# The load of the adapter's second factor waits for the gathers of K

## The chip, the cores and the metric

The program runs on the 8 cores of one Trainium2 chip. Every core works on one batch row and exchanges nothing with the others. The metric is the device time in microseconds of the slowest core. A core has five engines with queues of their own: TensorE (PE), VectorE (DVE), ScalarE (ACT), GpSimd (POOL) and SyncE (SP), which only issues transfers. All transfers of a core run on the same 16 DMA engines, whoever issues them; the profile shows SP's as queue q1 (hardware) and POOL's as q0 (software).

## The reference, cut to what matters

Each batch row `x` (128 tokens, 512 wide) passes an adapter matrix that is chosen by an id, a causal attention with 32 heads, and a second attention over a paged cache; an FFN with two low-rank adapters closes the chain.

```python
x = x + attn(x @ weight[adapter_id].T, wq, wk, wv, wo)                # phase 1
# phase 2: cached attention, 8 groups of 4 query heads, 512 cached keys + 128 new
q, k, v = rope(rmsnorm(x @ Wq.T)), rope(rmsnorm(x @ Wk.T)), x @ Wv.T
k_all = concat(k_cache[block_table], k); v_all = concat(v_cache[block_table], v)
o = softmax(q @ k_all.T * SCALE, masked past cache_seqlens) @ v_all @ Wo.T
# FFN with low-rank adapters
A_eff, B_eff = einsum(gate, lora_A), einsum(gate, lora_B)             # gate picks among 16
y = o @ kernel + bias + (o @ A_eff.T) @ B_eff.T + (o @ A_shared.T) @ B_shared.T
return x + y
```

The adapter's second factor is `lora_B`, 16 adapters of 32 rows by 512 columns: 1 MB, of which the gate keeps one adapter.

## The kernel before

The program writes an order by hand for each engine: `sync_program`, `pool_program`, `vector_program`, `scalar_program` and `tensor_program` are five lists of instructions, and semaphores (`ev(name)`) are all that ties them together. An instruction that waits holds up everything behind it on its engine.

**Phase 1** ends on TensorE with `out1T` (L1208), the output projection of the first attention. Behind it stand, in this order: `cached_kT(0)` (L1321), which transposes the cached keys of group 0 out of `k_raw` and waits for all four gathers of K (`ld_k` at 64); `proj_first` (L1263), the first projection of phase 2; `factor_aT` (L1231); `q2T_first` (L1309); `factor_b` (L1240), which reads `lb` and waits for `ld_lb`; `new_kT` (L1329); and the scores and projections of the first groups (L1356 to L1360, L1284). Only `factor_b` reads `lb`. Its tile is `kern`, which later takes the FFN's kernel, so the profile calls the load `kern<-in_lora_b`.

**Loads.** SP issues four small loads and then, once the second piece of the adapter matrix is there, the phase 1 weight in four pieces (`wa`), `la`, the weight of group 1 (`w_raw`), `wo1`, the weight of group 0, and `lb`. After these it waits for POOL's `newton` step (`po_nr_x` at 2) before the weight of group 2. POOL gathers K by four indirect transfers (`gather_keys`, L325) once the last piece of `wa` has landed, 512 KB each, 128 rows of 4 KB. It then computes one low half of a weight, waits for all of K, and gathers V in the same way; then come `newton(0)` and more low halves (L361).

**Splitting.** Phase 2 multiplies in pairs of a high and a low part. ScalarE and VectorE make the high parts of a weight (L967, L568), POOL and, for two pieces of group 1, VectorE (L573) the low ones. TensorE's projection of group 1 (L1284) waits for those.

Of the kernel before, what the change touches and what calls it, by code (L numbers as in the profile page):

```python
# [16 lines left out]
C = D // P  # L17
# [53 lines left out]
def build_program(nc, I, out):  # L71
    ctx = ExitStack()
    with ctx:
# [103 lines left out]
        def ev(name):  # L177
            if name not in sem_of:
                sem_of[name] = ctx.enter_context(nc.semaphore(name))
            return sem_of[name]  # L180

        def since(e, name, n):
            if n >= 1:
                e.wait_ge(ev(name), n)
# [28 lines left out]
        def pool_lows(g, chunks=C):  # L213

            return C * (g - 1) + chunks - sum((gv, c) < (g, chunks) for gv, c in VECTOR_LOWS)
# [50 lines left out]
        def sync_program(e):  # L266
            def load_weight(g):

                if g == 2:
                    e.wait_ge(ev("pe_q_first"), 2)  # L270
                if g > 2:
                    e.wait_ge(ev("lo_w"), pool_lows(g - 2))
                since(e, "dv_w_low", sum(gv == g - 2 for gv, c in VECTOR_LOWS) and
                      sum(gv <= g - 2 for gv, c in VECTOR_LOWS))
                e.dma_start(w_raw[g % 2][:, :, :], I["w_qkv2"][g, :, :, :]).then_inc(ev(f"ld_w{g % 2}"), 16)

            def load_output_weight(g):

                since(e, "pe_wo2", g - 1)
                e.dma_start(wo2_w[g % 2][:, :, :], I["w_o2"][g, :, :, :]).then_inc(ev(f"ld_wo2_{g % 2}"), 16)  # L280

            e.dma_start(ids[:, :], I["ids"]).then_inc(ev("ld_ids"), 16)
            e.dma_start(xT[:, :, :], I["x_t"]).then_inc(ev("ld_xT"), 16)
            e.dma_start(smalls[:, :], I["smalls"]).then_inc(ev("ld_smalls"), 16)
            e.dma_start(consts[:, :], I["consts"]).then_inc(ev("ld_consts"), 16)

            e.wait_ge(ev("ld_lw1"), 16)
            for c in range(C):
                e.dma_start(wa[:, c, :], I["w_qkv1"][:, c, :]).then_inc(ev(f"ld_wa{c}"), 16)
            e.dma_start(la[:, :, :], I["lora_a"]).then_inc(ev("ld_la"), 16)  # L290
            load_weight(1)
            e.dma_start(wo1[:, :, :], I["w_o1"]).then_inc(ev("ld_wo1"), 16)
            load_weight(0)
            e.dma_start(lb[:, :, :], I["lora_b"]).then_inc(ev("ld_lb"), 16)

            e.wait_ge(ev("po_nr_x"), 2)
            load_weight(2)
            load_output_weight(0)
            e.dma_start(a_eff[:, :, RANK:], I["a_shared"]).then_inc(ev("ld_ffn"), 16)
            e.dma_start(b_eff[RANK:2 * RANK, :], I["b_shared"]).then_inc(ev("ld_ffn"), 16)  # L300
            e.dma_start(b_eff[2 * RANK:, :], I["bias"]).then_inc(ev("ld_ffn"), 16)
            e.wait_ge(ev("pe_factor_b"), 1)
            e.dma_start(kern[:, :, :], I["ffn_kernel"]).then_inc(ev("ld_ffn"), 16)
            for i in range(GROUPS):
                if i + 3 < GROUPS:
                    load_weight(i + 3)
                if i + 1 < GROUPS:
                    load_output_weight(i + 1)
            for half in range(2):
                cols = slice(D // 2 * half, D // 2 * (half + 1))  # L310
                e.wait_ge(ev("dv_y"), half + 1)
                e.dma_start(out[:, cols], y[:, cols]).then_inc(ev("st_y"), 16)
            e.wait_ge(ev("st_y"), 32)
# [1288 lines left out]

        block = ctx.enter_context(nc.Block())
        block.sync(sync_program)
        block.gpsimd(pool_program)
        block.vector(vector_program)
# [69 lines left out]
```

## Time and profile before

| | us |
|---|---|
| median of 3 runs (lowest, highest) | 209.73 (209.43, 210.44) |
| the profiled execution, whole | 211.67 |
| its span on the slowest core, 2 | 209.9 |
| spans of the eight cores | 206.6 to 209.9 |
| TensorE busy on core 2 (93% of the span) | 195.1 |
| share of DMA in the chain that ended last | 18% |

Times in rows are microseconds from the start of a core's span. A timeline row gives start and duration, engine, line, operation, output and input, the count, and in brackets how long the engine was idle before it and what ended that. A window row gives for each engine its busy time and the number of instructions, then the granted TensorE clock as a share of 2.4 GHz (0.50 is the lower level of 1.2 GHz), the busy share of the DMA engines and what they moved in GB/s. The chain that ended last is followed back from the last instruction, at each step to what released it.

### The profile page before, as it was taken

The numbers are of one execution on the slowest core, as the hardware profiler recorded it, in microseconds if no ns is written. First come the engines' busy times: TensorE is split into PE (matmuls) and PEld (weight loads), VectorE is DVE, ScalarE is ACT, GpSimd is POOL, SyncE is SP. The second block draws the span as 40 slices with busy tenths as digits, with TensorE's granted clock in tenths as the row PEclk, the third lists the DMA queues.
The fourth block names the chain that finished last, engine by engine and source line by source line (L and its number), as shares of the span: only waits on it lengthen the run. The fifth ranks groups of instructions, "written<-read, shape, count | busy, mean of one in ns | idle before, by whom it ended". The sixth has DMA issues, their size and how long they took to land.

```text
span 209.9 us, 3544 instructions; the slowest of 8 cores (206.6 to 209.9 us)
## 1 busy us (share of the span) xinstructions
PE 195.1 (93%) x1105; PEld 153.8 (73%) x1105; DVE 147.8 (70%) x390; ACT 119.2 (57%) x354; POOL 102.9 (49%) x125
## 2 busy tenths in 40 slices
PE   7679999849969799999999999999999999999994
PEld 6468454648749568679968968986996887786993
DVE  1722598304798779978799889877879998677541
ACT  2221899211528577945865785785577578664500
POOL 4602500324430878399089459818927963670000
PEclk9999999975999999999999999999999999999999
DMA  5989999928699970741814435172300500510001
GB/s 81 206 206 309 322 347 312 337 102 263 155 290 307 315 292 10 299 147 56 293 20 191 148 152 200 21 285 72 128 0 3 200 0 0 156 50 0 0 3 50
DMA packets 6388, 33.19 MB, mean 158 GB/s; under 512 B 1345, under 2 KB 1857, under 8 KB 3810
## 3 DMA queue, kind: packets, MB, share of 16 engines
q1 hardware_dynamic: 4898, 27.72, 40.1%
q0 software_dynamic: 1472, 5.24, 9.0%
q8 instruction: 9, 0.15, 0.3%
q14 instruction: 9, 0.07, 0.1%
HBM read 32.70 MB, written 0.26 MB: 157 GB/s over the span
## 4 chain that ended last, share of the span: by engine, by line
PE 68%; DMA 18%; DVE 5%; POOL 3%; ACT 3%; issue 2%; SPq 1%; DVEq 0%; ACTq 0%; POOLq 0%
PE bank L1412 12%; DMA k_raw<-in_k_rows,rows 10%; PE pair L1428 10%; PE bank L1375 6%; DMA wa<-in_w_qkv 4%; PE pair L1360 4%; PE pair L1356 4%; PE pair L1357 4%; PE pair L1375 3%; PE bank L1284 2%; PE bank L1263 2%; PE bank L1285 2%; PE bank L1288 2%; PE pair L1321 2%; DMA lw<-in_adapters,rows 2%
## 5 line engine op out<-in xcount | busy, mean ns | idle before, releaser
L361 POOL TENSOR_TENSOR wg_l<-w_raw,wg_h 128x768 fp32r<-128x768 f32 x26 | 47.7, 1864 | 15.1 <-ACT wg_h L967 13.3
L973 ACT ACTIVATE prob<-prob,stats 128x640 f32<-128x640 f32 x32 | 26.6, 832 | 14.6 <-DVE stats L661 14.6
L661 DVE CUSTOM_DVE_ANT_0 prob<-pair,key_mask,stats 128x640 f32<-128x640 f32 x32 | 28.0, 876 | 6.0 <-PE pair L1360 6.0
L388 POOL TENSOR_TENSOR qk<-qk,qk_sin 128x512 f32<-128x512 f32 x7 | 8.9, 1278 | 28.3 <-DVE qk_sin L589 28.2
L1428 PE MATMUL pair<-wo_w,OT 128*128 128x512 f32 x48 | 21.6, 592 | 0.0
L1356 PE MATMUL pair<-KT_h,QT_h 128*128 128x320 f32 x64 | 20.6, 321 | 0.5 <-DVE QT_l L640 0.5
L1360 PE MATMUL pair<-KT_h,QT_l 128*128 128x320 f32 x64 | 19.9, 310 | 0.2 <-DVE QT_l L635 0.2
L1357 PE MATMUL pair<-KT_l,QT_h 128*128 128x320 f32 x64 | 19.8, 309 | 0.0
L673 DVE TENSOR_SCALAR prob<-prob,stats 128x640 f32<-128x640 f32 (+2 forms) x33 | 18.3, 579 | 0.3
L981 ACT ACTIVATE PT_h<-bank 128x512 fp32r<-128x512 f32 x26 | 15.4, 598 | 5.4 <-PE bank L1375 5.4
L680 DVE TENSOR_TENSOR PT_l<-bank,PT_h 128x512 fp32r<-128x512 f32 x26 | 17.2, 681 | 1.8 <-ACT PT_h L981 1.8
L398 POOL TENSOR_TENSOR V_l<-v_raw,V_h 128x512 fp32r<-128x512 f32 x8 | 11.7, 1459 | 12.2 <-ACT V_h L961 12.2
L1375 PE MATMUL bank<-consts,prob 128*128 128x128 f32 x104 | 15.4, 273 | 0.1
L1428 PEld LDWEIGHTS pair<-wo_w,OT 128*128 128x128 f32 x48 | 8.7, 190 | 8.6 <-issue 8.6
L1356 PEld LDWEIGHTS pair<-KT_h,QT_h 128*128 128x128 f32 x64 | 12.1, 188 | 2.3 <-DVE QT_l L640 1.0
L1375 PEld LDWEIGHTS bank<-consts,prob 128*128 128x128 f32 x104 | 12.4, 140 | 1.6 <-issue 0.3
L868 ACT ACTIVATE p<-p,nm 128x128 f32<-128x128 f32 x32 | 12.3, 386 | 0.9 <-DVE nm L514 0.9
L1412 PE MATMUL bank<-PT_h,V_h 128*128 128x512 f32 x28 | 12.9, 459 | 0.0
L1357 PEld LDWEIGHTS pair<-KT_l,QT_h 128*128 128x128 f32 x64 | 12.0, 188 | 0.8 <-issue 0.2
L1284 PE MATMUL bank<-wg_h,xT_h 128*128 128x512 f32 x28 | 11.2, 402 | 1.4 <-DVE wg_l L573 1.4
L1360 PEld LDWEIGHTS pair<-KT_h,QT_l 128*128 128x128 f32 x64 | 12.0, 188 | 0.4 <-DVE QT_l L635 0.4
L1412 PE MATMUL bank<-PT_l,V_h 128*128 128x512 f32 x28 | 11.2, 400 | 0.0
(229 smaller groups left out, 508.3 us busy)
## 6 DMA issues: line engine op xcount, KB each, us to landing
w_raw<-in_w_qkv SPq DMA_DIRECT2D x8, 1536.0 KB, 7.9
wo_w<-in_w_o SPq DMA_DIRECT2D x8, 1024.0 KB, 5.3
wa<-in_w_qkv SPq DMA_DIRECT2D x4, 384.0 KB, 6.7
la<-in_lora_a SPq DMA_DIRECT2D x1, 1024.0 KB, 11.5
wo<-in_w_o SPq DMA_DIRECT2D x1, 1024.0 KB, 20.1
kern<-in_lora_b SPq DMA_DIRECT2D x1, 1024.0 KB, 30.3
kern<-in_ffn_kernel SPq DMA_DIRECT2D x1, 1024.0 KB
xT<-in_x_t SPq DMA_DIRECT2D x1, 256.0 KB, 4.4
```

The source lines that it names most:

```text
L361: e.tensor_tensor(lo, raw, f32(hi), ALU.subtract).then_inc(ev("lo_w"), 1)
L661: e.tensor_tensor_reduce(out=prob[:, h, :].rearrange("p (a k) -> p a k", a=2), in0=pair[h % 2][:, :, 0:KEYS // 2], in1=key_mask[:, :].rear ...
L673: e.tensor_scalar(out=prob[:, h, keys], in0=prob[:, h, keys], scalar1=inv2[:, h:h + 1], scalar2=None, op0=ALU.mult).then_inc(ev("dv_norm"), 1)
L680: e.tensor_tensor(lo, pT2_bank(i, c), f32(hi), ALU.subtract)\
L973: e.activation(prob[:, h, :], prob[:, h, :], ACT.Exp, bias=nm2[:, h:h + 1], scale=-1.0, accum_out=sum2[:, h:h + 1]).then_inc(ev("ac_exp2"), 1)
L981: e.activation(pT2_parts(i, c)[0], pT2_bank(i, c), ACT.Copy).then_inc(ev("ac_pt"), 1)
L1356: e.matmul(o, QT_h[:, hc], KT_h[:, ks2], start=True, stop=False)
L1357: e.matmul(o, QT_h[:, hc], KT_l[:, ks2], start=False, stop=False)
L1360: last = e.matmul(o, QT_l[:, hc], KT_h[:, ks2], start=False, stop=True)
L1375: last = e.transpose(t[:, P * h:P * (h + 1)], prob[:, h, P * c:P * (c + 1)], ident)
L1412: last = e.matmul(b5, v, p, start=(c == 0 and m == 0), stop=(c == KC - 1 and m == 2))
L1428: last = e.matmul(wo2_bank(i), OT[:, P * h:P * (h + 1)], wo2_w[i % 2][:, h, :], start=(h == 0), stop=(h == R2 - 1))
```

## The change

SP gets one more wait. It stands ahead of the load of `lb` and lets it go only when all four gathers of K have landed (each adds 16 to `ld_k`, C is 4).

```diff
             load_weight(1)
             e.dma_start(wo1[:, :, :], I["w_o1"]).then_inc(ev("ld_wo1"), 16)
             load_weight(0)
+            e.wait_ge(ev("ld_k"), 16 * C)
             e.dma_start(lb[:, :, :], I["lora_b"]).then_inc(ev("ld_lb"), 16)
 
             e.wait_ge(ev("po_nr_x"), 2)
             load_weight(2)
```

On SP's queue, after the loads of `wo1` and of group 0's weight, the difference is this (`kern` is the tile of `lb`, the row behind it the weight of group 2):

```order
 L292 DMA wo<-in_w_o 128x2048
 L275 DMA w_raw<-in_w_qkv 128x3072
-L294 DMA kern<-in_lora_b 128x2048
+L295 DMA kern<-in_lora_b 128x2048 [waits ld_k]
 L275 DMA w_raw<-in_w_qkv 128x3072 [waits pe_q_first,po_nr_x]
 L280 DMA wo_w<-in_w_o 128x2048
```

Nothing changes its place; the load of `lb` has a wait that it did not have, and its line and all later ones are one higher. The other four engines have the same lists as before.

## Rows read from the trace of the kernel before

**Rows 1.** The page's slices: GB/s moved in 40 slices of 5.25 us.
```profile
GB/s 81 206 206 309 322 347 312 337 102 263 155 290 307 315 292 10 299 147 56 293 20 191 148 152 200 21 285 72 128 0 3 200 0 0 156 50 0 0 3 50
```

**Rows 2.** The chain that ended last, core 2: start, duration, what.
```profile
23.34 22.02 DMA k_raw<-in_k_rows,rows
```

**Rows 3.** Timeline of TensorE on core 2, from the end of phase 1.
```profile
40.72 1.95 PE L1208 MATMUL pair<-on,wo 128*128 128x128 f32 x16
45.40 1.12 PE L1321 MATMUL pair<-consts,k_raw 128*128 128x128 f32 x4 [2.72 <-DMA k_raw<-in_k_rows,rows]
...
55.20 1.06 PE L1240 MATMUL bank<-kern,gate_diag 128*32 128x512 f32 x8
...
60.51 0.50 PE L1284 MATMUL bank<-wg_h,xT_h 128*128 128x512 f32 x1 [1.44 <-DVE wg_l L573]
```

**Rows 4.** Windows of core 2: PE, PEld, DVE, ACT, POOL, then clock, DMA, GB/s.
```profile
44.00:45.00 1.00, 0.00 (x0) 0.00 (x0) 0.00 (x0) 0.00 (x0) 0.00 (x0) 0.82 0.08 33
...
50.00:51.00 1.00, 1.00 (x4) 0.73 (x4) 0.00 (x0) 0.00 (x0) 0.30 (x1) 0.50 1.05 332
```

**Rows 5.** Timeline of SP on core 2: the load of lb and the next one.
```profile
14.27 0.64 SPq L294 DMA_DIRECT2D kern<-in_lora_b  x1
55.87 0.33 SPq L275 DMA_DIRECT2D w_raw<-in_w_qkv  x1
```

**Rows 6.** Timeline of POOL on core 2: gathers of K and V, a low half.
```profile
19.57 0.98 POOL L325 DMA_INDIRECT k_raw<-in_k_rows,rows  x1 [9.87 <-DMA wa<-in_w_qkv]
...
45.61 0.96 POOL L325 DMA_INDIRECT v_raw<-in_v_rows,rows  x1 [6.19 <-DMA k_raw<-in_k_rows,rows]
...
57.70 1.93 POOL L361 TENSOR_TENSOR wg_l<-w_raw,wg_h 128x768 fp32r<-128x768 f32 x1
```

**Rows 7.** DMA issues of core 2: count, KB each, median us from issue to landing.
```profile
wo_w<-in_w_o SPq DMA_DIRECT2D x8, 1024.0 KB, 5.3
...
kern<-in_lora_b SPq DMA_DIRECT2D x1, 1024.0 KB, 30.3
```

**Rows 8.** The tile k_raw on core 2: its four gathers, issue to landing.
```profile
DMA to landing us min/median/max: 11.9/18.2/22.0
```

**Rows 9.** Timeline of TensorE on core 5.
```profile
45.51 0.66 PE L1321 MATMUL pair<-consts,k_raw 128*128 128x128 f32 x4 [1.22 <-DMA k_raw<-in_k_rows,rows]
...
52.34 1.06 PE L1240 MATMUL bank<-kern,gate_diag 128*32 128x512 f32 x8
```

**Rows 10.** Timeline of TensorE on core 3.
```profile
45.28 0.66 PE L1321 MATMUL pair<-consts,k_raw 128*128 128x128 f32 x4 [1.08 <-DMA k_raw<-in_k_rows,rows]
...
52.11 1.06 PE L1240 MATMUL bank<-kern,gate_diag 128*32 128x512 f32 x8
...
57.42 0.50 PE L1284 MATMUL bank<-wg_h,xT_h 128*128 128x512 f32 x1 [1.46 <-DVE wg_l L573]
```

**Rows 11.** Timeline of TensorE on core 7.
```profile
45.66 0.66 PE L1321 MATMUL pair<-consts,k_raw 128*128 128x128 f32 x4 [2.62 <-DMA k_raw<-in_k_rows,rows]
...
54.18 1.06 PE L1240 MATMUL bank<-kern,gate_diag 128*32 128x512 f32 x8
```

**Rows 12.** A window of core 3, columns as in rows 4.
```profile
61.00:62.00 1.00, 1.00 (x6) 1.00 (x5) 0.79 (x3) 0.25 (x1) 0.00 (x0) 0.50 1.07 385
```

**Rows 13.** Spans of cores and their mean granted clock.
```profile
core 2: 209.9 us, clock 0.984
core 3: 208.2 us, clock 0.984
...
core 5: 206.9 us, clock 0.992
...
core 7: 208.8 us, clock 0.984
```

**Rows 14.** Timeline of DVE on core 2: the low half that TensorE awaits.
```profile
57.87 2.58 DVE L573 TENSOR_TENSOR wg_l<-w_raw,wg_h 128x768 fp32r<-128x768 f32 x1
```

## Prediction

> **What bounds the kernel now.** I read the chain that ended last first. One transfer stands out in it: the last of the four gathers of K holds the end of the program for 22.02 us and lands at 23.34 + 22.02 = 45.36 [rows 2]. Then TensorE's order on core 2, the slowest: it ends the output projection of phase 1, idles 2.72 us, and starts the transposes of K (L1321) at 45.40 [rows 3]. So K arrives later than its first reader can run, which was free at 45.40 - 2.72 = 42.68. Third, the windows of the same stretch: the granted clock is down to 0.82 in the last microsecond of that idle time and stands at 0.50, the lower level of 1.2 GHz, at 50 to 51 [rows 4]. The wait is paid twice, as idle time and as slow matmuls after it.
>
> The other cores price the second part. From L1321 to the factor_b matmuls (L1240) core 2 takes 55.20 - 45.40 = 9.80 us [rows 3] and core 7 54.18 - 45.66 = 8.52 [rows 11]; both had waited over 2.6 us. Core 5, after 1.22 us, takes 52.34 - 45.51 = 6.83 [rows 9], and core 3, after 1.08 us, the same 6.83 [rows 10]. So 6.83 us is this stretch at full clock, and the fallen clock costs 1.69 us on core 7 and 2.97 on core 2. Behind L1240 the cores are alike: span less start of L1240 is 209.9 - 55.20 = 154.7 on core 2, 154.6 on core 5 and 154.6 on core 7 [rows 3, 9, 11, 13].
>
> **The new wait and its queue.** The edit adds one wait on SP and moves one DMA of 1024 KB, lb, from 14.27 [rows 5] to the landing of K. What is queued behind it on SP is the weight of group 2, which already waits for POOL's newton step until 55.87 [rows 5]. With K at 42 to 45 the new wait is over long before, so SP's later issues keep their releasers; cost zero. No instruction moves on any engine. POOL waits for the same semaphore as before and starts the gathers of V then, at 45.61 now [rows 6]; they move with K.
>
> **When K lands.** From 15 to 42 us the core moves 309 to 347 GB/s in each slice [rows 1]: the DMA engines are full, and lb lands at 14.27 + 30.3 = 44.6, beside K's last part [rows 5, 7]. Taking out 1.05 MB at 312 to 347 GB/s gives 3.0 to 3.4 us; K then lands at about 45.4 - 3.2 = 42.2. The other end is no gain, if the gathers run at a pace of their own. Taking the least landing time of 11.9 us for the first gather, it lands at 19.57 + 11.9 = 31.5 [rows 6, 8]; three more (1.57 MB) follow in 13.9 us, 113 GB/s, about 35% of the whole. But the V gathers, with nothing beside them, run at 332 GB/s [rows 4]. So K was held back by the shared engines, and I take 42.2. The value hardly decides: at any landing before 44.2 the late cores below wait for nothing.
>
> **What the wait gives back.** With K at 42.2 core 2 starts L1321 at 42.68, loses no clock, and its L1240 stands at 42.68 + 6.83 = 49.5: 2.72 + 2.97 = 5.7 us earlier, a span of 204.2. But the program's time is that of the slowest core, and others come out of phase 1 later. Core 5 was free at 45.51 - 1.22 = 44.29 [rows 9], core 3 at 45.28 - 1.08 = 44.20 [rows 10]; core 1 is of their kind. They gain only their own short waits: core 5 goes from 206.9 to 205.7 [rows 9, 13] and becomes the slowest. The span falls from 209.9 to 205.7, by 4.2 us, not by 5.7.
>
> **What the late load may cost.** lb is read by L1240 alone. Now it lands 55.20 - 44.6 = 10.6 us early on core 2, and that cover goes. Lower bound of its new landing: 1024 KB loads take 5.3 us [rows 7], so 42.2 + 5.3 = 47.5. Upper bound: it ends last of lb and V together, 3.15 MB at 325 GB/s = 9.7 us, plus what a load takes beyond its bytes, 5.3 - 1.05/0.325 = 2.1: 54.0. Between, if queues share as before, where K had 35% and SP's loads the other 65%, or 212 GB/s: 42.2 + 2.1 + 1.05/0.212 = 49.3. I take this, since it is the row with the same two queues at work. TensorE wants lb at 49.5 on core 2 and at 44.29 + 6.83 = 51.1 on core 5: nothing is lost.
>
> There is a reserve, too. Behind L1240 TensorE idles 1.44 us for the second low half of a weight (L573) [rows 3], and that DVE instruction takes 2.58 us from 57.87 [rows 14] beside POOL's L361, which runs from 57.70 to 59.63 [rows 6] and hangs on ScalarE's squares, not on lb. A factor_b up to 1.4 us late is absorbed there. So lb costs nothing up to 52.5 on core 5, and on core 2 too, which has 205.7 - 204.2 = 1.5 us in hand.
>
> The Trainium skill has a rule that speaks against this edit: "DMA: Bandwidth & Descriptors", section "Rules for kernel authors", says to issue a transfer early and wait for it late, so that its cost lies beside compute. By that rule the load should stay where it was, and what it would cost here is the late lb, a rival below; for K itself the rule holds, and both cannot be early on full engines.
>
> **The rivals.**
> (a) The clock falls later instead. On core 3 it did: the K wait cost it no clock, but after the 1.46 us idle for L573 the granted clock is 0.50 at 61 to 62 [rows 10, 12]; span less L1240 is 208.2 - 52.11 = 156.1 [rows 10, 13], 1.5 us more than elsewhere. Core 5, the same in all else, kept its clock. The cores that lost their clock at K did not lose it again, but after the edit all eight come to L573 as 1, 3 and 5 do now, so one of three is the only sample. If one of the late cores pays it, the span is 205.7 + 1.5 = 207.2. The Trainium skill, "TensorE: Matmul & The Clock Gate", Part 1, says that the activity window runs free of the kernel's start; the difference between cores 3 and 5 agrees with it.
> (b) lb comes too late. It needs a landing after 52.5. At 55, past the upper bound, core 5 waits 3.9 us, of which 2.4 is not absorbed, and the idle time is longer than the 2.72 behind which core 2's clock fell; at 2.97 us for that the span is 205.7 + 2.4 + 3.0 = 211.1, slower than now. Against it: V's first packets cannot start sooner than lb's, as both wait for K.
> (c) The gathers keep their pace of 113 GB/s and K still lands at 45.4: then nothing changes. The V rate speaks against it.
>
> **How the numbers follow.** The profiled execution took 211.67 us, 1.77 around its span of 209.9; the median is 209.73. Core 2's long stretch at the low clock (9.80 against 8.52) is 1.3 us of that difference of 1.94, and the next slowest core, 7, has 208.8 [rows 13]. Two ways to carry 205.7 over: 205.7 + 1.77 = 207.5; or from core 7, 209.73 - (208.8 - 205.7) = 206.6. The middle is 207.1, my forecast, chance 0.46; its own range is 205.4 (the whole 4.2 off the median) to 207.9. Rival (a) gives 207.1 + 1.5 = 208.6, chance 0.31. A lb between 52.5 and 54 gives about 208, chance 0.05. Rival (c) gives 209.7, chance 0.10. Rival (b) gives 209.73 + 1.2 = 210.9, chance 0.08 with all that I don't see. Half a per cent, 1.05 us, is about what a measurement of this kernel can tell from no change, so the border is 208.7. Faster: 0.46 + 0.05 + 0.19 of (a) = 0.70. Same: 0.12 of (a) + 0.10 = 0.22. Slower: 0.08. The range, 205.4 to 209.5, holds the forecast, (a) and the small case; it leaves out (b) and most of (c).
>
> **What would show it.** Right: the last K gather lands at 41.5 to 43, no core waits for it over half a microsecond, and L1321 to L1240 is 6.8 us on every core at a clock of 1.00; lb lands at 48 to 51; the slowest core is one of those latest out of phase 1. Wrong: K lands at 45 again (then (c)); TensorE waits for lb over 1.4 us before L1240 (then (b)); a clock of 0.50 behind the wait for L573 on the slowest core means (a).

## The result and the profile after

| | before, us | after, us |
|---|---|---|
| median (lowest, highest) of comparable runs | 209.67 (209.43, 210.44), 4 runs | 207.36 (206.98, 208.10), 4 runs |
| the profiled execution, whole | 211.67 | 208.10 |
| its span on the slowest core | 209.9 (core 2) | 206.3 (core 1) |
| spans of the eight cores | 206.6 to 209.9 | 202.4 to 206.3 |

The ratio of the two is 0.9888 with a 95% interval of 0.985 to 0.9925: 1.1% faster, some 2.3 us. Some executions of either kernel ran at a granted clock of 0.81 to 0.94 through long stretches on one or both dies (of the changed kernel 1 of 5 here and all 8 on another chip, where it was 2 of 11 of the kernel before) and are left out above; where an experiment had no others, its whole time is not compared and its rows are read from cores or stretches at full clock, and the cause is not settled.

The page of the changed kernel, answering to [rows 1]:

```profile
GB/s 105 181 211 348 311 342 342 211 253 302 306 300 351 319 33 133 173 203 46 262 70 137 250 55 205 91 218 95 108 0 3 203 0 0 130 79 0 3 0 51
...
PE 75%; ACT 7%; DVE 5%; issue 5%; DMA 4%; SPq 1%; POOL 1%; DVEq 0%; ACTq 0%; POOLq 0%
```

A slice is 5.16 us. In the eighth, 36 to 41 us, the traffic already falls to 211 GB/s, where it stood at 337 before; in the ninth it is 253 instead of 102 [rows 1]. The bytes are the same, 1 MB of them comes later. Of the chain that ended last, transfers are 4% instead of 18%, and what is left of them is the phase 1 weight: K is out of the chain [rows 2].

The tile `k_raw` on core 1, issue to landing, which answers to [rows 8]:

```profile
DMA to landing us min/median/max: 11.3/16.1/17.3
```

The timeline of TensorE on core 1, now the slowest, and of SP's queue there (start, duration, engine, instruction, in brackets the idle time before it):

```profile
41.80 1.95 PE L1209 MATMUL pair<-on,wo 128*128 128x128 f32 x16
43.59 0.60 PE L1322 MATMUL pair<-consts,k_raw 128*128 128x128 f32 x4
...
50.37 1.07 PE L1241 MATMUL bank<-kern,gate_diag 128*32 128x512 f32 x8
...
55.68 0.50 PE L1285 MATMUL bank<-wg_h,xT_h 128*128 128x512 f32 x1 [1.47 <-DVE wg_l L574]
...
63.48 0.60 PE L1376 MATMUL bank<-consts,prob 128*128 128x128 f32 x4
```
```profile
41.21 0.33 SPq L295 DMA_DIRECT2D kern<-in_lora_b  x1
...
51.04 0.33 SPq L275 DMA_DIRECT2D w_raw<-in_w_qkv  x1
```

The longest gather took 22.0 us on core 2 before [rows 8] and takes 17.3 here. K has landed by 41.21, where SP lets `lb` go, and TensorE reaches the transposes of K (L1322) at 43.59 without a wait. From there to `factor_b` (L1241) it is 50.37 - 43.59 = 6.78 us; on all eight cores this stretch is 6.77 to 6.82, where core 2 took 9.80 and core 7 8.52 [rows 3, 11]. SP's next load, the weight of group 2, leaves 51.04 - 50.37 = 0.67 us behind the start of `factor_b`, as on core 2 before (55.87 - 55.20) [rows 3, 5].

Core 2, the slowest before, stands for the cores that keep their clock; the row of GpSimd is the first gather of V, which starts when all of K is there:

```profile
42.55 0.60 PE L1322 MATMUL pair<-consts,k_raw 128*128 128x128 f32 x4
...
49.33 1.06 PE L1241 MATMUL bank<-kern,gate_diag 128*32 128x512 f32 x8
...
54.64 0.50 PE L1285 MATMUL bank<-wg_h,xT_h 128*128 128x512 f32 x1 [1.45 <-DVE wg_l L574]
...
61.05 0.60 PE L1376 MATMUL bank<-consts,prob 128*128 128x128 f32 x4
```
```profile
41.57 0.96 POOL L326 DMA_INDIRECT v_raw<-in_v_rows,rows  x1 [2.12 <-DMA k_raw<-in_k_rows,rows]
```

Core 2's `factor_b` stands 55.20 - 49.33 = 5.87 us earlier than in [rows 3], and its span is 203.9 instead of 209.9. Behind `factor_b` nothing changed there: 203.9 - 49.33 = 154.6, as in [rows 3, 13]. Core 1 has 206.3 - 50.37 = 155.9. Its windows show why:

```profile
57.00:58.00 1.00, 0.58 (x2) 0.58 (x3) 1.00 (x4) 0.92 (x2) 0.00 (x0) 0.54 1.01 324
58.00:59.00 1.00, 1.00 (x6) 1.00 (x5) 0.79 (x4) 0.80 (x2) 0.00 (x0) 0.50 0.93 328
```

Behind the idle 1.47 us for the low half of a weight (L574) the granted clock stands at 0.50, the lower level. Cores 1, 5 and 6 lose it there (span less L1241 155.9 to 156.0), the other five do not (154.5 to 154.6). This is rival (a), on three cores of eight, at a price of 1.4 us.

The cover of `lb` on core 6, where the trace has its landing:

```profile
41.32 0.33 SPq L295 DMA_DIRECT2D kern<-in_lora_b  x1
```
```profile
kern<-in_lora_b SPq DMA_DIRECT2D x1, 1024.0 KB, 8.1
```
```profile
49.47 1.06 PE L1241 MATMUL bank<-kern,gate_diag 128*32 128x512 f32 x8
```

It lands at 41.32 + 8.1 = 49.4 and is read at 49.47. Of the 10.6 us of cover under 0.1 is left here; cores 4, 5 and 7, the others whose trace has the landing, keep 2.0, 3.1 and 2.9 us.

### The profile page after: what moved, and what is told of

It is laid out like the page before. It is cut to its first block, busy times and chain, and to the rows that moved or that the text cites. A ratio compares the mean times of both kernels' runs of the same rounds, so it can differ in the third digit from the quotient of the medians.

```text
span 206.3 us, 3544 instructions; the slowest of 8 cores (202.4 to 206.3 us)
## 1 busy us (share of the span) xinstructions
PE 194.3 (94%) x1105; PEld 154.2 (75%) x1105; DVE 148.1 (72%) x390; ACT 119.3 (58%) x354; POOL 102.8 (50%) x125
## 4 chain that ended last, share of the span: by engine, by line
PE 75%; ACT 7%; DVE 5%; issue 5%; DMA 4%; SPq 1%; POOL 1%; DVEq 0%; ACTq 0%; POOLq 0%
PE bank L1413 12%; PE pair L1429 10%; PE bank L1376 6%; ACT p L869 5%; DMA wa<-in_w_qkv 4%; PE pair L1357 4%; PE pair L1361 4%; PE pair L1358 4%; PE pair L1376 3%; PE bank L1285 3%; PE bank L1286 2%; PE bank L1289 2%; PE pair L1457 2%; PE bank L1397 2%; PE pair L1322 2%
## 5 line engine op out<-in xcount | busy, mean ns | idle before, releaser
L1357 PE MATMUL pair<-KT_h,QT_h 128*128 128x320 f32 x64 | 21.3, 332 | 0.5 <-DVE QT_l L641 0.5
L1358 PE MATMUL pair<-KT_l,QT_h 128*128 128x320 f32 x64 | 20.4, 318 | 0.0
L1376 PE MATMUL bank<-consts,prob 128*128 128x128 f32 x104 | 15.4, 273 | 0.1
L1357 PEld LDWEIGHTS pair<-KT_h,QT_h 128*128 128x128 f32 x64 | 12.6, 197 | 2.3 <-DVE QT_l L641 1.0
L1376 PEld LDWEIGHTS bank<-consts,prob 128*128 128x128 f32 x104 | 12.4, 140 | 1.5 <-issue 0.3
L1358 PEld LDWEIGHTS pair<-KT_l,QT_h 128*128 128x128 f32 x64 | 12.6, 197 | 0.8 <-issue 0.2
L1361 PEld LDWEIGHTS pair<-KT_h,QT_l 128*128 128x128 f32 x64 | 12.6, 196 | 0.4 <-DVE QT_l L636 0.4
L1285 PE MATMUL bank<-wg_h,xT_h 128*128 128x512 f32 x28 | 11.3, 402 | 1.5 <-DVE wg_l L574 1.5
```

The source lines that it names most:

```text
L1285: e.matmul(b4, xT_h[:, c, :], wg_h[w][:, c, 0:QC], start=(n == 0), stop=False)
L1357: e.matmul(o, QT_h[:, hc], KT_h[:, ks2], start=True, stop=False)
L1358: e.matmul(o, QT_h[:, hc], KT_l[:, ks2], start=False, stop=False)
L1361: last = e.matmul(o, QT_l[:, hc], KT_h[:, ks2], start=False, stop=True)
L1376: last = e.transpose(t[:, P * h:P * (h + 1)], prob[:, h, P * c:P * (c + 1)], ident)
```

## The experiments

The theory: K's landing is set by the bytes beside it on full DMA engines, so 1 MB out of the way moves it by about 3 us; what that gives is the idle time ahead of the transposes, and the clock lost behind it. The rivals: K has a pace of its own; the wait for `lb` takes the place of the wait for K; the clock falls elsewhere.

**Half of the load early.** Half the bytes stay beside K; the other half waits.

```diff
+            e.dma_start(lb[:, 0:C // 2, :], I["lora_b"][:, 0:C // 2, :]).then_inc(ev("ld_lb"), 16)
             e.wait_ge(ev("ld_k"), 16 * C)
-            e.dma_start(lb[:, :, :], I["lora_b"]).then_inc(ev("ld_lb"), 16)
+            e.dma_start(lb[:, C // 2:, :], I["lora_b"][:, C // 2:, :]).then_inc(ev("ld_lb_late"), 16)
```

> Half of lb (512 KB) is loaded where it was, the other half waits for K. Theory: K's landing moves with the bytes that are queued beside it, so it lands about halfway between 45.3 (before) and 41.2 (after), at 42.7 to 43.7; the cores that are latest out of phase 1 wait for nothing, the others under 1 us, no clock falls at K, and the time is that of the changed kernel, 207 to 208.5. Rival: what counts is that SP's queue is empty of lb at all; then half of it holds K until 44.5 or later, and the time is 208.5 to 210.

Core 1:

```profile
42.21 0.66 PE L1324 MATMUL pair<-consts,k_raw 128*128 128x128 f32 x4 [0.97 <-DMA k_raw<-in_k_rows,rows]
...
49.04 1.07 PE L1243 MATMUL bank<-kern,gate_diag 128*32 128x512 f32 x8
```

Part of the wait is back: 0.97 us here, none to 0.97 over the cores. The first gather of V, some 0.24 us behind K's landing, starts at 42.4 on the mean of the eight cores. On the same chip it is 44.1 with the whole load early (the filled wait, below) and 40.8 and 40.9 with the whole load later (by one step, and behind V, both below); the two profiles of the changed kernel have 41.0 and 40.9, the second of the kernel before 44.0. So half the bytes are worth some 1.6 us and all of them 3.1 to 3.2, and the rival falls; K lands half a microsecond ahead of the range that was expected. The slowest core, 0, does not wait for K. The one execution took 207.0 us; one is too few to tell it from the changed kernel.

**Before and after once more, on one chip.** Nothing is edited; the wait for K in another execution was the question.

> The kernel before, unchanged, for a second profile. Theory: TensorE waits 1 to 3 us for K on every core; where the wait is over 2 us the granted clock falls to 0.50 behind it and the stretch from K's transposes to factor_b takes 8.5 us or more, elsewhere 6.8. Rival (the fall of the clock in the first profile was an accident): 6.8 us on every core whatever the wait.

> The changed kernel, unchanged, in more rounds. Theory: 207 to 208, 0.985 to 0.993 of the kernel before; no wait for K on any core; the slowest core is one that comes late out of phase 1 or one whose clock falls behind the wait for L573. Rival (its gain in the first comparison was a matter of the chip): 0.995 or more.

Core 1 of the kernel before, and the first gather of V there in both:

```profile
42.69 0.66 PE L1321 MATMUL pair<-consts,k_raw 128*128 128x128 f32 x4 [1.75 <-DMA k_raw<-in_k_rows,rows]
...
49.52 1.06 PE L1240 MATMUL bank<-kern,gate_diag 128*32 128x512 f32 x8
```
```profile
42.91 0.96 POOL L325 DMA_INDIRECT v_raw<-in_v_rows,rows  x1 [5.22 <-DMA k_raw<-in_k_rows,rows]
```
```profile
40.65 0.96 POOL L326 DMA_INDIRECT v_raw<-in_v_rows,rows  x1 [0.50 <-DMA k_raw<-in_k_rows,rows]
```

Every core of the kernel before waits for K, 0.65 to 1.75 us, and no core of the changed one. The gathers of V start at 44.0 on the mean before and at 40.9 after. But on the four cores at full clock (0 to 3) L1321 to L1240 is 6.83 us, 49.52 - 42.69 on core 1: none loses its clock behind the wait. The waits over 2.6 us of [rows 3, 11] belong to the first profile, where K landed 1.5 us later still (gathers of V at 45.5 on the mean, 45.61 in [rows 6]). So the expectation that a wait over 2 us costs the clock was not put to the test here, as no wait was that long. On three of the four (0, 2 and 3) the clock falls behind L573 instead, as on core 0 with 64.70 - 51.43 = 13.27 us from L1240 to the transposes of the probabilities against 11.73 on core 1: rival (a) belongs to the kernel before as well. The whole times there, 215.05 us (median of 3) and 214.29 (of 6), are not compared, so the ratio that was expected stays undecided here.

**The wait filled with work.** If the idle time costs a lower clock behind it, filling it with matmuls nobody needs should give that part back. The kernel before, with four passes of 256 columns ahead of the transposes:

```diff
+            def fill_wait():
+                e.wait_ge(ev("dv_s1"), HH * STEPS)
+                for _ in range(2):
+                    e.matmul(b5[:, 0:2 * P], ident, consts[:, 0:2 * P], start=True, stop=True)
...
             out1T()
+            fill_wait()
             cached_kT(0)
```

> The kernel before, with two more fp32 matmuls of 128x256 on TensorE between the end of phase 1 and the transposes of K (about 0.9 us; their result is overwritten). K lands as before, at 45 to 45.7. Theory (wait and clock are separate prices): the idle time ahead of K falls under 2 us on every core, the granted clock stays at 1.00, the stretch from K's transposes to factor_b is 6.8 us on all cores, and the slowest span is 45.7 + 6.8 + 154.6 = 207.1, or 208.6 where the clock falls at the later wait: a time of 208 to 209.3. Rival (the idle time is all that counts): 209.5 or more.

Core 4:

```profile
42.64 1.03 PE L1327 MATMUL bank<-consts 128*128 128x256 f32 x4
...
45.25 0.66 PE L1321 MATMUL pair<-consts,k_raw 128*128 128x128 f32 x4 [1.58 <-DMA k_raw<-in_k_rows,rows]
...
52.08 1.06 PE L1240 MATMUL bank<-kern,gate_diag 128*32 128x512 f32 x8
```

6.83 us on every core, as full clock wants, and still the time is 209.12 us (median of nine runs), the ratio to the kernel before 0.9992 (0.9964 to 1.002). It lies in the range that the theory named only because the kernel before takes no more on this chip, 209.05; between the two there is nothing, which is what the rival says. So the lower clock behind the wait was no standing part of the time: by the interval it is worth at most 0.8 us in these runs. The waits that stay, 0.24 to 1.58 us, are those of K.

**The load later by one step.** `lb` waits until TensorE has transposed K.

```diff
-            e.wait_ge(ev("ld_k"), 16 * C)
+            e.wait_ge(ev("pe_kt"), 1)
             e.dma_start(lb[:, :, :], I["lora_b"]).then_inc(ev("ld_lb"), 16)
```

> lb waits until TensorE has transposed K of group 0, so it is issued 2 to 3.5 us later than in the changed kernel and lands at 50 to 52. Theory: factor_b starts up to 2 us later on the cores that are early out of phase 1, and the idle time ahead of the projection of group 1 (1.46 us) shrinks by as much; the time is within 0.5 us of the changed kernel's, 207 to 208. Rival (there is no reserve, each microsecond passes through): 208.5 to 209.5, with the 1.46 us of idle time still there.

The whole times (230.8 to 233.6 us) are not compared. Core 3 keeps its clock through the stretch; its rows, and a window over all of it:

```profile
42.32 0.60 PE L1322 MATMUL pair<-consts,k_raw 128*128 128x128 f32 x4
...
50.84 1.06 PE L1241 MATMUL bank<-kern,gate_diag 128*32 128x512 f32 x8 [1.67 <-DMA kern<-in_lora_b]
...
61.07 0.60 PE L1376 MATMUL bank<-consts,prob 128*128 128x128 f32 x4
```
```profile
46.00:62.00 16.00, 13.79 (x88) 11.21 (x87) 12.23 (x34) 8.65 (x38) 4.92 (x13) 1.00 1.00 304
```

`lb` leaves at 41.46 to 43.27, 1.7 us later on the mean than after the change, and now every core waits for it, 0.76 to 4.19 us (the longest on cores at a lower clock). On core 3 `factor_b` stands 50.84 - 42.32 = 8.52 us behind L1322 instead of 6.78, 1.74 us late. But the next landmark, the transposes of the probabilities (L1376), is 61.07 - 42.32 = 18.75 us behind it, and on core 2 after the change 61.05 - 42.55 = 18.50. So 1.5 us of the 1.74 are absorbed, the idle time ahead of L1285 is gone, and the rival (no reserve) falls on this core. What the wait did to the whole time stays open.

**The load behind V.** `lb` waits for all gathers of V.

```diff
-            e.wait_ge(ev("ld_k"), 16 * C)
+            e.wait_ge(ev("ld_v"), 16 * C)
             e.dma_start(lb[:, :, :], I["lora_b"]).then_inc(ev("ld_lb"), 16)
```

> lb waits for the four gathers of V instead of K. Theory: V alone lands at 50 to 51, lb 5.3 us later at about 56; factor_b waits 5 to 7 us, of which 1.4 are absorbed, and the granted clock falls behind it, 1.7 to 3.0 us: 212 to 216. Rival (factor_b is off the path): 207 to 208.5.

The whole times (234.6 to 236.4 us) are not compared. Core 1, mean clock 0.984, and a window of it:

```profile
41.96 0.60 PE L1322 MATMUL pair<-consts,k_raw 128*128 128x128 f32 x4
...
54.91 1.94 PE L1241 MATMUL bank<-kern,gate_diag 128*32 128x512 f32 x8 [6.11 <-DMA kern<-in_lora_b]
```
```profile
55.00:56.00 1.00, 1.00 (x8) 0.11 (x8) 0.00 (x0) 0.00 (x0) 0.00 (x0) 0.50 1.01 430
```

This is rival (b) made true: `lb` leaves at 50.03, TensorE idles 6.11 us for it, and the clock is 0.50 behind. From L1322 to the end core 1 has 209.1 - 41.96 = 167.1 us; core 2 after the change has 203.9 - 42.55 = 161.4. Too late a load costs core 1 5.8 us, and cores 0, 2 and 3 by the same sum 7.2 to 7.4, more than the change brings.

**How much lateness is absorbed.** The changed kernel, with 1.39 us of matmuls nobody needs ahead of `factor_b`:

```diff
                 e.wait_ge(ev("ac_t1"), STEPS - VECTOR_STEPS)
+                for _ in range(3):
+                    e.matmul(b6[:, 0:2 * P], ident, consts[:, 0:2 * P], start=True, stop=True)
                 for m in range(C):
```

> The changed kernel with three fp32 matmuls of 128x256 on TensorE directly ahead of factor_b (1.3 us by the two of the filled kernel, 0.87; their result is overwritten). Theory: the path to the projection of group 1 goes over POOL's low half, not over factor_b, so the 1.46 us of idle time ahead of that projection shrinks to 0.1 to 0.3 and what follows factor_b's old place (152 to 155 us behind it) ends where it did: spans and time within 0.4 us of the changed kernel's. Rival: no reserve, 1.3 us more.

Core 0, at full clock (cores 0 to 3 read alike):

```profile
47.44 1.46 PE L1241 MATMUL bank<-consts 128*128 128x256 f32 x6
48.83 1.06 PE L1243 MATMUL bank<-kern,gate_diag 128*32 128x512 f32 x8
...
53.10 0.50 PE L1287 MATMUL bank<-wg_h,xT_h 128*128 128x512 f32 x1
...
59.52 0.60 PE L1378 MATMUL bank<-consts,prob 128*128 128x128 f32 x4
```

From the first filler to the transposes of the probabilities (L1376, here L1378) it is 59.52 - 47.44 = 12.08 us; without fillers, on core 2 above, 61.05 - 49.33 = 11.72. Of the 48.83 - 47.44 = 1.39 us added, 0.36 pass. The wait is gone from the row of L1287. What absorbs the rest is VectorE. Behind `factor_b` on TensorE stands `new_kT`, and VectorE needs its result ahead of its low half, so VectorE is late as well. GpSimd's low half, then VectorE, on core 0:

```profile
50.04 1.85 POOL L362 TENSOR_TENSOR wg_l<-w_raw,wg_h 128x768 fp32r<-128x768 f32 x1
```
```profile
51.16 1.02 DVE L609 TENSOR_TENSOR qk<-qk,qk_sin 128x256 f32<-128x256 f32 x1
52.10 0.94 DVE L574 TENSOR_TENSOR wg_l<-w_raw,wg_h 128x768 fp32r<-128x768 f32 x1
```

VectorE on core 2 of the changed kernel:

```profile
51.66 0.43 DVE L609 TENSOR_TENSOR qk<-qk,qk_sin 128x256 f32<-128x256 f32 x1
52.00 2.58 DVE L574 TENSOR_TENSOR wg_l<-w_raw,wg_h 128x768 fp32r<-128x768 f32 x1
```

The low half starts 52.10 - 47.44 = 4.66 us behind the first filler, where it started 52.00 - 49.33 = 2.67 behind `factor_b`: 1.99 us later. GpSimd's is over by then (50.04 + 1.85 = 51.89), and VectorE's takes 0.94 us instead of 2.58, so that it ends only 0.35 us later. The 1.99 are, to 0.01, the 1.39 of the fillers and 0.59 that L609 takes longer beside GpSimd (1.02 against 0.43). So the reserve is what VectorE loses beside GpSimd. It absorbs 1.0 us here and 1.5 in the run with the load one step later, about the 1.44 of idle time [rows 3]; but what TensorE awaits there is late itself when `factor_b` is. The whole time, 214.41 us, is not compared.

**The reserve itself taken away.** The idle time waits for VectorE's second low half (`weight_low(1, 2)`), which runs beside a GpSimd one. It goes to directly behind the first, out of that overlap; e5 makes the move in the kernel before, e6 in the changed one.

```diff
             weight_low(1, 0)
+            weight_low(1, 2)
...
             rotate_first(1, 2)
-            weight_low(1, 2)
             factor_b_out()
```

> The kernel before, with VectorE's second low half of group 1's weight (L573) moved up to directly behind the first, where VectorE has 3.9 us to spare. Theory: it takes about 0.95 us there instead of 2.58, TensorE's 1.46 us of idle time ahead of the projection of group 1 goes, and the time falls by 1 to 2 us, to 207.7 to 208.7; the K wait and the clock fall behind it stay. Rival: the next wait on VectorE takes it back, 209.3 to 209.9.

> The changed kernel with the same move of L573. Theory: the idle time behind which the clock fell on three cores of the changed kernel goes, so no core's clock falls there, and the time is 1.5 to 3 us below the changed kernel's, 204.5 to 206. Rival: the clock falls whatever the idle time, or the next wait takes its place: 207 to 208.

VectorE and then TensorE on core 0 of the changed kernel with the move:

```profile
45.39 1.82 DVE L574 TENSOR_TENSOR wg_l<-w_raw,wg_h 128x768 fp32r<-128x768 f32 x2
```
```profile
49.54 1.06 PE L1241 MATMUL bank<-kern,gate_diag 128*32 128x512 f32 x8
...
53.21 0.39 PE L1285 MATMUL bank<-wg_h,xT_h 128*128 128x512 f32 x1
...
58.76 0.60 PE L1376 MATMUL bank<-consts,prob 128*128 128x128 f32 x4
```

Both halves now take 1.82 us, 0.91 each, where the second alone took 2.58 [rows 14]. `factor_b` to the transposes is 9.22 us instead of 11.72, and no clock is lost behind it. In the kernel before, core 0 shows the same stretch, with the wait for K still there:

```profile
43.34 0.66 PE L1321 MATMUL pair<-consts,k_raw 128*128 128x128 f32 x4 [1.39 <-DMA k_raw<-in_k_rows,rows]
...
50.17 1.06 PE L1240 MATMUL bank<-kern,gate_diag 128*32 128x512 f32 x8
...
59.41 0.60 PE L1375 MATMUL bank<-consts,prob 128*128 128x128 f32 x4
```

It took 206.72 us (median of three runs), the ratio to the kernel before 0.9892 (0.9817 to 0.9967): as much as the change under study, from another place, and more than the 1 to 2 us that were expected. The clock that was expected to fall behind K stays up: the stretch to `factor_b` is 6.83 us on all cores. The two add up. The changed kernel with the move took 204.86 and 205.1 us in its two comparable executions of seven (spans 199.3 to 203.1 in the first), beside 209.3 for the kernel before on that chip: the best version here. On another chip it was run again, beside the changed kernel:

> The changed kernel with L573 moved up, once more with more rounds beside the kernel before. Theory: from factor_b to the first transposes of group 0's probabilities it takes 9.2 us instead of 11.7, as in its first profile, no core's clock falls there, and the time is 2.0 to 2.7 us below the changed kernel's and 4 to 5 us below the kernel before. Rival (the first figures, 204.9 and 205.1, were a matter of the chip): within 1 us of the changed kernel's.

> The changed kernel once more beside the kernel before and the one with L573 moved. Theory: 1.5 to 3 us below the kernel before, no wait for K on any core, 11.7 us from factor_b to the first transposes of group 0's probabilities at full clock. Rival (the first gain was a matter of the chip): within 1 us of the kernel before.

The whole times there (225.0 to 232.5 us and 225.5 to 228.9) are not compared. But cores 4 to 7 can be, over the executions in which all four had a mean clock of 0.97 or more: their spans are 205.85 us on the mean for the kernel before (10 executions), 203.75 for the changed kernel (8) and 201.4 for the one with the move (6). So there, too, the change brings 2.1 us and the move another 2.4, as expected, and both rivals fall. The stretches repeat, core 4 with the move and core 6 without:

```profile
49.26 1.06 PE L1241 MATMUL bank<-kern,gate_diag 128*32 128x512 f32 x8
...
58.49 0.60 PE L1376 MATMUL bank<-consts,prob 128*128 128x128 f32 x4
```
```profile
47.88 1.06 PE L1241 MATMUL bank<-kern,gate_diag 128*32 128x512 f32 x8
...
59.61 0.60 PE L1376 MATMUL bank<-consts,prob 128*128 128x128 f32 x4
```

9.23 us against 11.73. In the one without, three of the six cores at full clock lose the clock behind L574 (span less L1241 156.0); no core waits for K.

**The same fillers without the reserve.** The fillers of above ahead of `factor_b`, in the version with the move.

> The changed kernel with L573 moved up, and the same three matmuls ahead of factor_b. Theory: the move has used up the reserve, so now the 1.3 us pass through: span less the start of the first of them is 1.0 to 1.3 us more than in the kernel with the move alone (152.1), and the time 205.8 to 206.5 instead of 204.9 to 205.1. Rival (factor_b is off the path in any case): no more than 0.3 us.

Core 1, at full clock up to there:

```profile
49.19 1.46 PE L1241 MATMUL bank<-consts 128*128 128x256 f32 x6
...
60.39 0.60 PE L1378 MATMUL bank<-consts,prob 128*128 128x128 f32 x4
```

60.39 - 49.19 = 11.20 us, against 9.22 without fillers: all of the 1.39 us passes, and 0.59 more, which makes 2.0 where 1.0 to 1.3 were expected. The 0.59 is L609 again, which takes 1.01 us beside GpSimd's low half on this core and 0.43 without fillers. With VectorE's low half out of the overlap nothing absorbs the lateness any more: the reserve lay there. The whole time, 213.8 us, is not compared.

## Why the prediction came out as it did

- **The sign and the size.** Forecast 207.1 us; measured 207.36, and by the ratio 0.9888 x 209.67 = 207.3. Inside the range, 0.2 to 0.3 from the forecast. In the profiled executions the span fell by 209.9 - 206.3 = 3.6 us, not by 4.2.
- **K's landing.** Right in size: 3.2 us by bytes over rate, 3.1 measured on one chip and 3.2 on another, and half of it for half the bytes. Rival (c) falls. Where it lands was named too late: 39.0 to 41.3 (first gather of V less 0.24), not 41.5 to 43. The first profile of before had K later than usual, and the estimate started from it.
- **The wait and the stretch behind it.** No wait for K on any core and 6.77 to 6.82 us on all eight, as said. SP's queue cost nothing, as said.
- **"The wait is paid twice".** This step failed as a statement on the kernel: it held for the execution that was read. There K landed 1.5 us later than in the second profile, the five cores that waited 2.25 to 2.87 us lost their clock (2.97 us on core 2, 1.69 on the others), and the three that waited 1.08 to 1.59 did not. In the second profile no core at full clock waits over 1.75 us and none loses its clock there, and the kernel with the wait filled has the same time as the kernel before. What the wait costs in general is its idle time, 0.65 to 1.75 us on the cores of the second profile. The forecast's span of 205.7 is that of a late core that had kept its clock, so the 2.97 us do not enter it. Of the two ways to carry it over to the median, 205.7 + 1.77 = 207.5 leaves the lost clock out and comes nearer; the other, by core 7's 208.8, takes the 1.69 us of that core in and gives 206.6.
- **Which core sets the end.** A core that is late out of phase 1, as said: core 1 (L1322 at 43.59), the second latest. There the clock fell behind L574, which the prediction had named as the sign of rival (a). So the profiled execution is rival (a): price 1.4 where 1.5 stood. It came out at a span of 206.3 and not 207.2, since the core left phase 1 earlier than the 44.29 us assumed. These two errors against the forecast's 205.7 go in opposite directions, and that they nearly cancel is luck. The latest core, 0, kept its clock and has 205.4, close to the forecast. In the other comparable executions the slowest spans are 205.2 to 205.6; whether a clock fell there no trace shows. The prediction weighed forecast and rival (a) as exclusive, at one core of three; it was three of eight here, three of six cores at full clock in the repeat of the changed kernel, and three of four in the second profile of the kernel before, so that a part of its price stands on both sides. The Trainium skill, "TensorE: Matmul & The Clock Gate", Part 1, has an activity window that runs free of the kernel's start; that the same idle 1.45 to 1.47 us costs the clock on three cores and not on five agrees with it.
- **The late load.** It lands at 43.9 to 49.4 on the four cores that show it, where 48 to 51 was named, with K. That is enough, by under 0.1 us on core 6. The reserve of 1.44 us is about right in size (1.0 and 1.5 absorbed), but not in its mechanism: the prediction took the wait for L573 to be independent of `factor_b`, since GpSimd's half is. VectorE's is not; it starts later with `factor_b`, and what absorbs the lateness is that it leaves the overlap with GpSimd. With the load 1.7 us later every core waits for it, and with the load behind V, rival (b) costs 5.8 to 7.4 us. The Trainium skill ("DMA: Bandwidth & Descriptors", "Rules for kernel authors") says to issue early and wait late. The load behind V shows what too late costs here; for K, which was waited for, the gain came from holding another load back.
- **What stays open.** The waits of the cores that leave phase 1 last (1.08 to 1.59 us on cores 1, 3 and 5 of the first profile, 1.40 and 1.19 on cores 0 and 3 of the second) explain 1.1 to 1.6 of the 2.3 us. A clock lost behind the wait now and then can add at most 0.8, by the filled wait. The rest can be K's scatter from one execution to the next; no run shows it.

## What to carry to other kernels

When the DMA engines are full, ask of each transfer when its reader wants it: a load whose reader comes later can give its place to one that is waited for. The awaited transfer then lands earlier by the bytes over the engines' rate (1 MB, 3.1 us here); the time falls by less (2.3 us), as the cores that come last had waited less. Before pricing a loss of clock, look whether a second profile of the same kernel has it. Measure a reserve by pushing work into it, and look which engine absorbs it: idle time in front of an instruction need not be independent of what comes late. After such a change the load that was moved has little slack left (under 0.1 us on one core, 2.0 to 3.1 on three others), so the next change around it must be made with that in view.

## What the runs showed of the hardware

- An idle time of 1.45 to 1.47 us, the same on all cores and in the same place, lowers the granted clock to 0.50 on three of eight cores and leaves it at 1.00 on the others. In the first profile of the kernel before, idle times of 2.25 to 2.87 us ahead of the transposes lowered it on all five cores that had them and 1.08 to 1.59 on none of the other three; in the second, 1.19 to 1.75 us lowered it there on none of the four cores at full clock.
- The low half on VectorE takes 0.91 us by itself and 2.58 beside GpSimd's (L361), and L609 0.43 us by itself and 1.02 beside it. On core 1 of the changed kernel the two rows are these:

```profile
52.87 1.94 POOL L362 TENSOR_TENSOR wg_l<-w_raw,wg_h 128x768 fp32r<-128x768 f32 x1
```
```profile
53.04 2.59 DVE L574 TENSOR_TENSOR wg_l<-w_raw,wg_h 128x768 fp32r<-128x768 f32 x1
```

GpSimd's ends at 52.87 + 1.94 = 54.81, and 0.91 us behind that is 55.72; VectorE's ends at 53.04 + 2.59 = 55.63. It reads as if VectorE stood still until GpSimd was done. The Trainium skill, "SBUF — State Buffer", "Who interferes with whom", says that an instruction of VectorE with two SBUF inputs contends with a GpSimd one that reads SBUF; these rows agree. Moving the instruction ahead by some 6 us (to about 3.5 us behind the start of the transposes of K, from 9.5), into a stretch without such a neighbour, was worth as much as the whole change.
